# Slot table of a routed feed-forward layer: number format of its products, engine that builds their rows, and the work placed between its batches

**Profile.** The page is one execution under the profiler, slowest core; times in us unless marked ns, Lnnn a source line. Parts: engine busy times, 40 slices in busy tenths (PEclk is TensorE's granted clock), DMA queues, the critical chain, the costliest instruction groups (busy, mean ns, idle before and its releaser), DMA issues.

```text
span 855.5 us, 14938 instructions
## 1 busy us (share of the span) xinstructions
PE 767.6 (90%) x3616; PEld 581.1 (68%) x3618; DVE 553.5 (65%) x1157; ACT 382.9 (45%) x643; POOL 327.1 (38%) x235
## 2 busy tenths in 40 slices
PE   3799999989998999987999998999999999999805
PEld 1677888878765444464787876878878888887601
DVE  3765545247869849486566786676767767677447
ACT  3432233122133572103366775566756766666400
POOL 1000000002772510001366665666667666667500
PEclk9899999999999999999999998999999999999958
DMA  9805500032011252001498999798987989986689
GB/s 343 299 0 211 159 1 1 1 120 103 15 45 40 99 208 62 37 13 52 98 241 227 227 266 276 192 253 231 224 242 190 273 233 253 257 191 117 98 261 349
DMA packets 55199, 139.19 MB, mean 163 GB/s; under 512 B 7553, under 2 KB 7681, under 8 KB 54657
## 3 DMA queue, kind: packets, MB, share of 16 engines
q1 hardware_dynamic: 37088, 94.99, 31.4%
q0 software_dynamic: 18080, 43.82, 25.2%
HBM read 100.00 MB, written 38.80 MB: 162 GB/s over the span
## 4 chain that ended last, share of the span: by engine, by line
PE 72%; DVE 8%; DMA 8%; issue 5%; POOL 3%; ACT 2%; DVEq 1%; SPq 1%; ACTq 0%; POOLq 0%
PE ps L1017 7%; PE ps L1019 6%; PE ps L1020 6%; PE ps L790 6%; PE ps L792 6%; PE ps L791 6%; PE ps L805 6%; DMA work<-h_rows,stage_in 4%; PE ps L967 3%; PE ps L1061 3%; PE ps L1057 3%; PE ps L1058 3%; PE ps L930 3%; PE ps L785 2%; PE ps L1044 2%
## 5 line engine op out<-in xcount | busy, mean ns | idle before, releaser
L510 POOL DMA_INDIRECT expert_sums<-scratch,stage_out x80 | 182.2, 2278 | 117.0 <-DVE stage_in L1463 56.3
L1019 PE MATMUL ps<-hi_ring,xgT_hi 128*128 x320 | 133.4, 417 | 4.2 <-DVE w_big L1474 4.2
L1020 PE MATMUL ps<-w_big,xgT_hi 128*128 x320 | 126.3, 395 | 0.0
L493 POOL DMA_INDIRECT work<-h_rows,stage_in x82 | 83.0, 1012 | 105.1 <-DVE stage_in L1428 64.1
L1474 DVE TENSOR_TENSOR w_big<-w_big,hi_ring (+1 forms) x64 | 111.6, 1748 | 0.0
L681 ACT ACTIVATE hi_ring<-w_big (+1 forms) x64 | 94.5, 1484 | 0.0
L451 POOL TENSOR_TENSOR xs<-xs,scratch 128x512 f32<-128x512 f32 x12 | 15.7, 1312 | 198.5 <-DVEq L1327 198.5
L1017 PE MATMUL ps<-hi_ring,xgT_lo 128*128 x320 | 87.1, 395 | 0.0
L1523 DVE TENSOR_SCALAR scratch<-ps 128x512 f32<-128x512 f32 x80 | 55.2, 690 | 35.7 <-PE ps L1017 34.2
L1527 DVE TENSOR_TENSOR scratch<-scratch 128x256 f32<-128x256 f32 x80 | 34.1, 426 | 68.2 <-ACT scratch L736 68.2
L1019 PEld LDWEIGHTS ps<-hi_ring,xgT_hi 128*128 128x128 f32 x320 | 60.8, 190 | 14.5 <-issue 5.1
(11 more groups left out here) (235 smaller groups left out, 1523.2 us busy)
## 6 DMA issues: line engine op xcount, KB each, us to landing
w_big<-in_gate_dram SPq DMA_DIRECT2D x32, 512.0 KB, 4.4
w_big<-in_up_dram SPq DMA_DIRECT2D x32, 512.0 KB, 6.5
w_big<-in_down_dram SPq DMA_DIRECT2D x32, 512.0 KB, 5.5
expert_sums<-scratch SPq DMA_DIRECT2D x1, 4352.0 KB, 16.9
xs<-in_x_dram SPq DMA_DIRECT2D x4, 1024.0 KB, 10.3
expert_sums<-scratch SPq DMA_DIRECT2D x16, 256.0 KB, 2.0
w_qh<-expert_sums SPq DMA_DIRECT2D x8, 512.0 KB, 9.7
w_big<-expert_sums SPq DMA_DIRECT2D x8, 512.0 KB, 10.5
```

The source lines that it names most:

```text
L493: pool.indirect_dma_start(out=xg[:, slot, :], out_offset=None, in_=h2_dram, in_offset=bass.IndirectOffsetOnAxis(ap=stage_in[:, slot:slot + ...
L510: pool.indirect_dma_start(out=acc_dram[par], out_offset=bass.IndirectOffsetOnAxis(ap=stage_out[:, par:par + 1], axis=0), in_=ye[:, par, :] ...
L1019: pe.matmul(ps[:, 2 + par, :], xgT_hi[:, par, cols], w_hi[:, :, kc, :], start=(kc == 0), stop=False)
L1020: mm = pe.matmul(ps[:, 2 + par, :], xgT_hi[:, par, cols], w_lo[:, :, kc, :], start=False, stop=False)
```

**Old kernel.**

| what | value |
|---|---|
| time, median of 3 (lowest, highest) | 861.23 us (860.99, 864.58) |
| the profiled execution: its time | 857.29 us |
| the profiled execution: its span | 855.5 us |
| PE busy over the span | 767.6 us (90%) |
| DVE, ACT, POOL busy over the span | 553.5, 382.9, 327.1 us |
| stretch 363.0 to 390.4 us: PE busy, DVE busy, ACT busy | 22.35, 19.96, 0.70 us |
| stretch 363.0 to 390.4 us: granted clock of TensorE | 0.96 |

**Computes.**

```python
flat = hidden.reshape(-1, Dd)                    # 2048 tokens x 512
logits = flat @ router_w.T
scores = jnp.sqrt(jax.nn.softplus(logits))
_, idx = jax.lax.top_k(scores + expert_bias, K)  # K = 4 of E = 32
...
def body(acc, xs):                               # once for each expert
    wg, wu, wd, p = xs
    return (acc + p[:, None] * _clamped_swiglu(flat, wg, wu, wd), None)
out, _ = jax.lax.scan(body, jnp.zeros_like(flat), (gate_w, up_w, down_w, probs.T))
out = out + _clamped_swiglu(flat, shared_gate_w, shared_up_w, shared_down_w)

def _clamped_swiglu(x, wg, wu, wd):
    g = jnp.clip(x @ wg.T, -ALPHA, ALPHA)
    u = jnp.clip(x @ wu.T, -ALPHA, ALPHA)
    return jax.nn.silu(g) * u @ wd.T
```

**Modification.** The place rows and tile rows become fp32r tensors in the same memory, so that each of the 64 products is an fp32r product. For batches 0, 1, 2, 4, 5 and 7 ScalarE writes the place rows, as the square of (place minus column) for each of the eight pairs and then relu(1 minus that square) over the whole batch; VectorE keeps all tile rows, and the place rows of batches 3 and 6. TensorE takes the down products of the third group in two halves, before batches 1 and 3, and the two gate/up products of the last group before batches 5 and 7. VectorE's clip for the first of these moves from before the last batch to behind it. On ScalarE the two SiLU of the third group and the four copies of its down products stand between the batches.

```diff
@@ -48,6 +48,7 @@
 BY_PE = (3, 5, 7)
 XRING = 4
 BATCHES = NT * K // BATCH
+PLACES_BY_ACT = (0, 1, 2, 4, 5, 7)
 SA, CA, GA, SB, CB, GB = range(6)
 ROWS = (GA, GB, SB, CB)
 Q = 32
@@ -192,8 +193,8 @@
         actT_hi = over("actT_hi", "work", 2 * C * GC + 2 * D, [P, 2, I])
         actT_lo = over("actT_lo", "work", 2 * C * GC + 2 * D + 2 * I, [P, 2, I])
 
-        at_place = w_flat[:, 3 * C * D:3 * C * D + 2 * BATCH * P].rearrange("p (b n j) -> p b n j", b=2, j=P)
-        at_tile = work[:, 2 * C * GC:2 * C * GC + 2 * BATCH * TABW].rearrange("p (b n u) -> p b n u", b=2, u=TABW)
+        at_place = over("at_place", "w_qh", 3 * C * D, [P, 2, BATCH, P])
+        at_tile = over("at_tile", "work", 2 * C * GC, [P, 2, BATCH, TABW])
 
 
         x_loaded = [sem(f"x_loaded{g}") for g in range(NG)]
@@ -228,6 +229,7 @@
         slots_ready, tab_ready, tables_ready, route_over = (sem(n) for n in ("slots_ready", "tab_ready", "tables_ready", "route_over"))
         ended_ready, ended_row = sem("ended_ready"), sem("ended_row")
         batch_ready, batch_used = sem("batch_ready"), sem("batch_used")
+        squared, places_ready = sem("squared"), sem("places_ready")
         clip_ready, silu_ready, actS_ready = sem("clip_ready"), sem("silu_ready"), sem("actS_ready")
         sy_done, sy_read = sem("sy_done"), sem("sy_read")
         sums_begun = [sem(f"sums_begun{n}") for n in range(2)]
@@ -260,7 +262,6 @@
                 number["SG", g, m] = len(number)
 
         HALF = NG // 2
-        IN_AT = (3, 6)
         LAST = NG - 1
 
         tnum = {}
@@ -662,12 +663,26 @@
                 sc.wait_ge(clip_ready, n + 1)
                 sc.activation(te[:, n % 2, :], te[:, n % 2, :], ACT.Silu).then_inc(silu_ready, 1)
 
-            def shared_rows(g):
-                for t in range(GT * g, GT * (g + 1)):
+            def shared_rows(g, tiles=range(GT)):
+                for t in (GT * g + j for j in tiles):
                     sc.wait_ge(sy_done, t + 1)
                     if t >= 2:
                         sc.wait_ge(sums_begun[t % 2], 16 * (t // 2 + (t % 2 == 0)))
                     sc.activation(srow[:, t % 2, :], ps[:, 6 + t % 2, :], ACT.Copy).then_inc(sy_read, 1)
+
+            def place_rows(b):
+
+                sc.wait_ge(slots_ready, 1)
+                if b >= 2:
+                    sc.wait_ge(batch_used, b - 1)
+                for n in range(BATCH):
+                    k, i = divmod(b * BATCH + n, NT)
+                    ins = sc.activation(at_place[:, b % 2, n, :], iota_f[:, :], ACT.Square,
+                                        bias=slot_f[:, 1, k, i:i + 1], scale=-1.0)
+                ins.then_inc(squared, 1)
+                sc.wait_ge(squared, PLACES_BY_ACT.index(b) + 1)
+                sc.activation(at_place[:, b % 2], at_place[:, b % 2].bitcast(F32), ACT.Relu,
+                              bias=ones_col[:, 0:1], scale=-1.0).then_inc(places_ready, 1)
 
             def x_high(t, par, first=False):
 
@@ -698,9 +713,16 @@
             score(LAST)
             shared_silu(1, 1)
             shared_rows(1)
-            for m in range(IC):
-                shared_silu(2, m)
-            shared_rows(2)
+            shared_silu(2, 0)
+            for b in range(2):
+                place_rows(b)
+            shared_silu(2, 1)
+            place_rows(2)
+            shared_rows(2, range(2))
+            place_rows(4)
+            shared_rows(2, range(2, GT))
+            place_rows(5)
+            place_rows(7)
             shared_silu(LAST, 0)
             shared_silu(LAST, 1)
 
@@ -921,9 +943,9 @@
                     w = (sg_w, su_w)[m % 2]
                     product(("SG", g, m), [(w[:, kc, (m // 2) * P:(m // 2 + 1) * P], qh[:, kc, g * GC:(g + 1) * GC]) for kc in range(C)])
 
-            def shared_out(g):
+            def shared_out(g, tiles=range(GT)):
                 pe.wait_ge(actS_ready, IC * (g + 1))
-                for t in range(GT * g, GT * (g + 1)):
+                for t in (GT * g + j for j in tiles):
                     if t >= 2:
                         pe.wait_ge(sy_read, t - 1)
                     for m in range(IC):
@@ -951,9 +973,17 @@
             def slot_table():
 
                 for b in range(BATCHES):
-                    if b in IN_AT:
-                        shared_in(LAST, (IN_AT.index(b),))
+                    if b == 1:
+                        shared_out(2, range(2))
+                    if b == 3:
+                        shared_out(2, range(2, GT))
+                    if b == 5:
+                        shared_in(LAST, (0,))
+                    if b == 7:
+                        shared_in(LAST, (1,))
                     pe.wait_ge(batch_ready, b + 1)
+                    if b in PLACES_BY_ACT:
+                        pe.wait_ge(places_ready, PLACES_BY_ACT.index(b) + 1)
                     for n in range(BATCH):
                         mm = pe.matmul(ps[:, 4, 0:TABW], at_place[:, b % 2, n, :], at_tile[:, b % 2, n, :],
                                        start=(b == 0 and n == 0), stop=(b == BATCHES - 1 and n == BATCH - 1))
@@ -984,10 +1014,9 @@
             prefix()
             shared_out(1)
             shared_in(2)
-            shared_out(2)
             tiles_experts()
             slot_table()
-            shared_in(LAST, range(len(IN_AT), 2 * IC))
+            shared_in(LAST, range(2, 2 * IC))
             pe.wait_ge(slots_ready, 1)
             transpose_x(0, 0, 0, 0, first=True)
             pe.wait_ge(tables_ready, 1)
@@ -1405,18 +1434,20 @@
                 for n in range(2):
                     ve.wait_ge(h2_stored[n], 8 * NG)
                 for b in range(BATCHES):
-                    if b == BATCHES - 1:
-                        shared_clip(LAST, 0)
                     if b >= 2:
                         ve.wait_ge(batch_used, b - 1)
                     for n in range(BATCH):
                         k, i = divmod(b * BATCH + n, NT)
-                        ve.tensor_scalar(at_tile[:, b % 2, n, :], iota_f[:, 0:TABW], slot_f[:, 0, k, i:i + 1],
-                                         from_none[:, i:i + 1], ALU.is_equal, ALU.mult)
+                        ins = ve.tensor_scalar(at_tile[:, b % 2, n, :], iota_f[:, 0:TABW], slot_f[:, 0, k, i:i + 1],
+                                               from_none[:, i:i + 1], ALU.is_equal, ALU.mult)
+                    if b in PLACES_BY_ACT:
+                        ins.then_inc(batch_ready, 1)
+                        continue
                     k, i = divmod(b * BATCH, NT)
                     ve.tensor_tensor(at_place[:, b % 2], iota_f[:, :].rearrange("p (n j) -> p n j", n=1).to_broadcast([P, BATCH, P]),
                                      slot_f[:, 1, k, i:i + BATCH].rearrange("p (n j) -> p n j", j=1).to_broadcast([P, BATCH, P]),
                                      ALU.is_equal).then_inc(batch_ready, 1)
+                shared_clip(LAST, 0)
                 ve.wait_ge(batch_used, BATCHES)
 
                 left = rt[:, 2].rearrange("p t e -> p (t e)")[:, 0:TABW]
```

**After the run.** The kernel now needs 1.2% less time.

The changed kernel takes 849.91 us (median of 4, 847.51 to 853.20), the kernel before beside it 861.11 us. The ratio is 0.9876, 95% interval 0.9842 to 0.9910: about 1.2% faster. The profiled execution of the changed kernel has a time of 847.51 us and a span of 845.8 us.

The account below looks back on a forecast made before the run. TensorE was to set the stage's pace: 3.9 us wait, 7 us down, 7 us gate/up, 8 us table, about 1.5 us short waits, ending 11.4 us sooner. 861.2 minus about 11 gave 850 us, range 845.5 to 855.5.

Parts of the forecast that it names:

- The stage ends near 379 us, 11.4 us sooner: End of the eighth table batch: from 390.4 us to near 379 us, with the work behind it moving along.
- TensorE waits 3.9 us instead of 2 for the first tile rows: Start of the stage: TensorE waits until about 355.5 us for VectorE's first tile rows.
- Halving the records brings the 64 products from 16.4 to about 8 us: Table products on TensorE: one record each instead of two, at 16.4 us over 128, 0.13 us a record.
- Behind the first wait stand 7 us of down products, 7 us of gate/up products, 8 us of table and about 1.5 us of short waits: TensorE's work and waits from about 355.5 us until the eighth batch ends near 379 us.
- The pieces that the forecast listed for the kernel before: Old stage, 351.6 to 390.4 us: down, gate/up and table products, waits for place rows and gating, given as 38.8 us.
- ScalarE makes a batch of place rows in about 3.5 us: Place rows on idle ScalarE: 0.31 us per 128 elements, 1.05 us per 1024; VectorE needs 1.2 us a batch.
- VectorE's share falls under TensorE's: In the stage, VectorE falls from 25.9 us to about 19 us (16.2 plus 2.4), under TensorE's 22 us.
- If only the products kept their old time, the gain would be 4 to 5 us: Fallback case for the stage: only the table products fail to get shorter; gain 4 to 5 us.
- the strongest way to the other side: ScalarE at 6 us or more a batch, products still 16.4 us: stage no shorter, 863 us; slower given 0.03.

**Why the prediction was right.**

The changed kernel took 849.91 us, 1.2% less than the 861.11 us of the kernel before (ratio 0.9876, 0.9842 to 0.9910); 850 us was forecast. **The main cause:** between the end of the third group's gate/up products and the end of the slot table, TensorE had 3.2 us less to wait (7.00 to 3.82 us) and 8.7 us less to do (31.72 to 23.05 us), which shortened this stage from 38.7 to 26.9 us. The products of the table left half as many matmul records (their busy time fell from 16.4 to 9.8 us), ScalarE made most of the place rows that TensorE had waited 5.1 us for, and down and gate/up products filled the time between the batches. No single part carries it. With the fp32r format alone the kernel took 858.96 us and the stage 35.3 us; with TensorE's old order put back into the changed kernel it took 860.79 us, the time of before; with the format put back 855.35 us; with all place rows back on VectorE 853.78 us. ScalarE's part and the new order were not tried alone.

- *The stage ends near 379 us, 11.4 us sooner.* From its own start the stage shrank by 11.85 us (in the trace it ended at 381.0 us, having begun 2.5 us late). The mechanism held: TensorE sets the new pace. Putting the plain fp32 format back lengthened the stage by 7.75 us, all of it TensorE's busy time, with its wait unchanged at 3.8 us.
- *TensorE waits 3.9 us instead of 2 for the first tile rows.* 3.82 us, and no other wait.
- *Halving the records brings the 64 products from 16.4 to about 8 us.* They took 9.8 us of busy time. The forecast took a record to last as long as before, 0.13 us; sixteen fp32r records in a row took 2.29 to 2.48 us here at full clock, 0.14 to 0.16 us each, and the first batch of eight, behind the wait, 1.42 us. This term was too small by 1.8 us.
- *Behind the first wait stand 7 us of down products, 7 us of gate/up products, 8 us of table and about 1.5 us of short waits.* Counted from the start of each piece to the start of the next, they took 7.6, 6.3, 9.1 and 0 us. The down products had taken 8.8 us in the kernel before, and no reason was given for the 7. The short waits did not exist. (The pieces that the forecast listed for the kernel before, 8.8, 7.0, 16.4, 5.1 and 2 us, add up to 39.3 us and not 38.8: the records of neighbouring products overlap a little in time.) The sum of all, 23.0 us, came within 0.5 us of the forecast because two terms that were too small (down products and table, 1.7 us together) met two that were too large (gate/up products and short waits, 2.2 us); that closeness is luck.
- *ScalarE makes a batch of place rows in about 3.5 us.* Eight squares took 2.43 us and the relu 1.15 us, and six batches kept it busy for 21.6 us. It was just fast enough: its last rows were ready at 379.53 us and the last batch began at 379.67 us. No table load stands between the SiLU, the squares and the relu. This agrees with the Trainium skill, "ScalarE: Activation LUTs", section "Table sets: the hidden batching unit", which says that cheap functions, relu among them, are in every set; that the square needs no load beside SiLU is what this trace shows.
- *VectorE's share falls under TensorE's.* Its tile and place rows took 18.4 us against TensorE's 23.05 us. Without ScalarE's help VectorE was busy for 27.9 us of the stage instead of 21.3 us, TensorE waited 6.8 us and the stage was 3.5 us longer.
- *If only the products kept their old time, the gain would be 4 to 5 us.* The changed kernel with plain fp32 products gained 5 us (855.35 against 860.3 us).
- *The 863 us of the strongest way to the other side* needed ScalarE at 6 us a batch and products at their old 16.4 us; they took 3.6 and 9.8.

What the sum left out is the clock (1.00 is 2.4 GHz, 0.50 is 1.2 GHz). I had treated TensorE's waits as lost time only. Behind such waits came stretches at a lower granted clock, while TensorE worked without a pause: 0.73 over the 6.3 us behind the single wait in the changed kernel, and 0.81, 0.73 and 0.58 behind three waits of 2.0, 3.0 and 3.0 us in the kernel with the old order put back, where the average over the stage was 0.82. That is why putting the old order back cost 11.2 us of stage where I expected 6 to 7 before I ran it: 6.0 us of waits and 5.2 us of the same products at a lower clock. Filling those waits with 28 products that nothing reads kept the clock at 1.00 and shortened the stage from 38.1 to 31.5 us (time 850.2 against 860.79 us). The Trainium skill, "TensorE: Matmul & The Clock Gate", section "What's actually happening", says that activity releases the throttle of the array; the clock of 1.00 with the waits filled agrees. Not every wait was followed by a fall: behind two waits of 1.5 us in the kernel before the clock stayed at 1.00, and behind the 2.0 us wait ahead of the down products it was 0.81 in the kernel before and 1.00 with the format alone. Between the kernel before and the changed one the clock is a small part of the gain. An estimate from the windows, the length of a stretch times what its clock lacks to 1.00, gives 2.7 us lost before (8.83 us at 0.81 and 2.94 us at 0.65) and 1.7 us after (6.27 us at 0.73), so about 1 us of the 11.85. It weighs more on what a part is worth when another is missing. The last batch of the kernel before, behind its wait of 2.1 us:

```profile
387.44:390.38 2.94, 2.94 (x17) 2.94 (x18) 0.00 (x0) 0.00 (x0) 0.00 (x0) 0.65 0.00 0
```

The profiled executions differ by 9.7 us and not by 12: the changed one entered the stage 2.5 us late. 1.7 us of that came before 200 us, behind a lower clock (0.66 against 0.83 between 190 and 200 us) where the code is the same; with the format alone the clock there was 1.00. How often it falls one way or the other was not tried, and it is one reason why a difference of 2 us between two single executions means little.

**What to carry to other kernels.**

Where two engines take turns, sum each engine's work in the new order and find which one sets the pace. A cheaper instruction on TensorE is worth its full price only once nothing makes TensorE wait: here the fp32r format alone shortened the traced stage by 3.4 us and gave no gain clear of noise in the time, but with the other two parts in place it was worth 7.75 us of stage and 5.4 us between the medians. A wait of TensorE can cost twice, once for itself and once for the products behind it, so read the granted clock behind it, and put independent work between dependent batches before making the batches shorter; where there is none, even useless products in the wait can pay.

**What the runs showed of the hardware.**

- A product of 128x128 with 128x102 in fp32r left one record, and sixteen in a row took 1.97 to 2.48 us at full clock (1.97 us with the old order put back, 2.29 to 2.48 us in the changed kernel). In plain fp32 the same product left two records and a batch of eight took 1.8 to 2.0 us.
- In the changed kernel the fall of the clock came behind the wait, not in it. Its windows view, cut at the end of its only wait:

```profile
354.14:358.04 3.90, 0.08 (x1) 0.00 (x1) 3.90 (x12) 0.00 (x0) 0.00 (x0) 1.00 0.00 0
358.04:364.31 6.27, 6.27 (x18) 3.53 (x19) 3.84 (x16) 4.08 (x10) 0.00 (x0) 0.73 0.00 0
```

- Elsewhere the fall began within the wait. With all place rows on VectorE, the wait ahead of the first batch and the stretch behind it:

```profile
351.44:356.47 5.03, 0.08 (x1) 0.00 (x0) 5.02 (x13) 0.00 (x0) 0.00 (x0) 0.72 0.00 0
356.47:362.44 5.97, 5.97 (x16) 3.66 (x17) 5.97 (x18) 0.60 (x1) 0.00 (x0) 0.66 0.00 0
```

- In the kernel with the old order put back, the 6.2 us behind 3.0 us of waiting had a mean clock of 0.73, and the 7.8 us behind the next 3.0 us one of 0.58.
- The same code does not always meet the same clock: between 190 and 200 us it was 0.83 in the kernel before, 0.66 in the changed one and 1.00 with the format alone.
